# Two tiles' ranks per step in steps 2 to 5, chosen rows gathered at step 8, feed forward stage in steps 10 to 28

## The chip, the cores and the metric

The kernel runs on one core of a Trainium2 chip. The metric is device time in microseconds (us), the median of several executions. Before the change it is 1736.74 us, the median of three (1729.13 to 1737.16). One execution was taken by the hardware profiler: 1734.38 us, of which 1732.6 are its span. The core has TensorE (PE, with its weight loads PEld), VectorE (DVE), ScalarE (ACT), GpSimd (POOL) and SyncE (SP), which here only issues transfers.

## The reference

Eight sequences of 1024 tokens go through one block: an embedding table with 64 adapted rows, a state space layer and a feed forward layer that only 128 of the 1024 tokens of a sequence take (the 128 with the highest router logit). Cut to what matters:

```
h   = W_adapted[x]                                   # 8 x 1024 x 512
p   = layernorm(h) @ Wx                              # B (128), C (128), delta_bias (32)
d   = softplus(delta_bias[..., :, None] + B[..., None, :])     # 32 heads x 128 states
hst = exp(d_t * A) * hst + d_t * d_t                 # scan over the 1024 tokens
h   = h + ((hs . C) + xg * Dp) * sigmoid(...) @ Wo
xn  = layernorm(h); logits = xn @ Wr + br
tokens, weights = top_k(logits, 128)                 # per sequence
out = h; out[tokens] += (softmax(weights) * (gelu(xn[tokens] @ W1 + b1) @ W2 + b2)
```

W1 is 512 x 2048, W2 is 2048 x 512; all of it is float32.

## The kernel before, in words

A pass b runs over the 32 heads of sequence b, one head a step (h = 0 to 31). While the scan of sequence b runs, the same pass prepares sequence b + 1 ("pre": layernorm, projections, gate; eight tiles of 128 tokens, one every three steps), finishes sequence b - 1 ("post": gate, Wo product, second layernorm, router logit, one tile every three steps) and runs the selection and the feed forward stage ("ffn") of sequence b - 2. So passes 2 to 6 have all four parts, passes 0 and 1 no ffn, pass 7 no pre. After the last scan come a pass 8 (post of the last sequence, ffn of the last but one) and a pass 9 (ffn of the last sequence alone).

Each engine has one instruction queue that is worked off in order; within a step the order is written out in the function `one` of that engine, and engines wait on each other's semaphores. What hangs together around the change:

- ACT works a head in four operations of 1024 columns: exp (L498, the first of a step), square of the head before (L452), ln (L507), exp of the head before (L457). L498 waits for `ps_z`, which PE writes (L632, `next_z`) one step earlier; PE's L632 for head h + 1 waits for ACT's L498 of head h.
- DVE scans a head (L907), two steps behind. In step 5 (and 11, 17, 31) its last part is the layernorm statistics of two tiles (L978, L981); ACT waits for them in the same step (L563).
- The selection is `router` on DVE. In step 2 the maximum of the logits (L868), then for each of the eight token tiles a rank (L876, 1024 columns: how many logits are greater), which step by the table `RANKS` (L58). In `SUM_STEP` the ranks under 128 are marked and their weights summed (L880, L883, L885), and PE sums over partitions (L726, waits for L885). One step later DVE writes one-hot rows (L889) and weights (L893, L895), and PE multiplies them into the slot list (L731). Another step later DVE copies the indices (L899, L900).
- In `FX_STEP` (`SUM_STEP` + 3) POOL gathers the chosen rows (L428); a step later PE transposes them (L737) and ACT copies them (L587).
- The feed forward stage has 16 weight chunks of 512 KB in four buffers. Chunks 0 to 7 are W1, two in every other step (L751, 16 matmuls a step), with ACT's copy a step later (L554) and one gelu of 2048 columns with two table loads (L590, L591) after the last. Chunks 8 to 15 are W2, one a step (L758). `chunk_step` (L62) gives the step, counted from `FX_STEP`. DVE adds the bias (L1049) and scales (L1052) after the last chunk.
- PE's other work in a step: transposes of a pre tile (L662, L670, L672), the Wx product (L613 into ps_p), the Wg product (L613 into ps_t, L704), transposes of a post tile (L686) and its Wo product (L613 into ps_b), and in steps 4g + 2 and 4g + 3 half a contraction of the states with C (L643, waits for the scan of the last head of the group before).
- The pre parts end in step 25, the last post product stands in step 28. In steps 29 to 31 PE has only the heads and contractions.

Of the kernel before, what the change touches and what calls it, by code (L numbers as in the profile page):

```python
# [54 lines left out]

WO_STEP = 6

RANKS = {2: (0, 1), 3: (1, 2), 4: (2, 3), 5: (3, 4), 6: (4, 5), 7: (5, 6), 8: (6, 8)}  # L58
SUM_STEP = 8
FX_STEP = SUM_STEP + 3  # L60

def chunk_step(c):  # L62
# [4 lines left out]
def build(nc, ids, W, delta_t, train_row, train_col, Wx, Wg, bg, Wo, A_t, Dp, Wr, br, W1, b1_t, W2, b2, out):  # L67
# [7 lines left out]
    with ctx:  # L75
# [132 lines left out]
        def wait(eng, s, value):  # L208

            if value > 0:  # L210
                eng.wait_ge(s, value)
# [388 lines left out]
        def _(pe):  # L600
# [16 lines left out]
            def one(b, pre=False, ssm=False, before=False, post=False, ffn=False):  # L617
# [33 lines left out]
                for h in range(H):  # L651
# [61 lines left out]
                    if ffn:  # L713
                        if h < 2:
# [4 lines left out]
                            else:  # L719
                                wait(pe, s_lr, 2 * (b - 2) + 1)  # L720
                            pe.matmul(ps_f[:, :], ones[:, :], one_hot[:, 4 * h:4 * h + 4, :], start=True, stop=True)\
                              .then_inc(s_lb, 1)
                        if h == SUM_STEP:
                            wait(pe, s_es, b - 1)
                            wait(pe, s_lr, 2 * (b - 1))
                            pe.matmul(ps_f[:, 0:1], ones[:, :], weigh[:, 3, 0:1], start=True, stop=True).then_inc(s_zs, 1)  # L726
                        if h == SUM_STEP + 1:
                            wait(pe, s_rv, b - 1)
# [36 lines left out]
        def _(dve):  # L765
# [90 lines left out]
            def router(b, step, count):  # L856

                def chain(ins):
                    count[0] += 1
                    ins.then_inc(s_r, 1)  # L860

                def chained():
                    dve.wait_ge(s_r, links + CHAIN * b + count[0])

                flat = logit_row[:, :, :].rearrange("p k n -> p (k n)")
                if step == 2:
# [3 lines left out]
                    dve.tensor_scalar(small[:, 2:3], small[:, 3:4], -1.0, None, ALU.mult).then_inc(s_rmax, 1)  # L870
                if step in RANKS:
                    junk = one_hot[:, :, :].rearrange("p t c -> p (t c)")
                    for t in range(*RANKS[step]):
                        low = L - P - P * t
                        chained()
                        chain(dve.scalar_tensor_tensor(junk, flat, logit[:, t:t + 1], ahead[:, low:low + L], ALU.subtract, ALU.is_gt,  # L876
                                                       accum_out=rank[:, 5, t:t + 1]))
                if step == SUM_STEP:
                    chained()
# [5 lines left out]
                    dve.tensor_reduce(weigh[:, 3, 0:1], weigh[:, 2, :], axis=AX.X, op=ALU.add).then_inc(s_es, 1)  # L885
                if step == SUM_STEP + 1:

# [8 lines left out]
                    chain(dve.tensor_scalar(token_no[:, :], token_no[:, :], float(L), None, ALU.add))  # L896
                if step == SUM_STEP + 2:
                    dve.wait_ge(s_sl, b + 1)
# [193 lines left out]
```

## Time and profile before

| what | us |
|---|---|
| median of three | 1736.74 |
| profiled execution, its own time | 1734.38 |
| its span | 1732.6 |
| DVE busy | 1389.8 (80%) |
| ACT busy | 1351.9 (78%) |
| PE busy | 1327.2 (77%) |
| POOL busy | 654.5 (38%) |

How to read it: three engines are near 80% of the span, none at 100%, so each is the limit somewhere. Which one, and in which steps, is read from stretches of one pass. The five passes with all parts (2 to 6) are alike; pass 5 runs from 1004.60 us (L498 of its step 0) to 1197.80 us and stands for them. The starts of L498 are the clock of the steps.

### The profile page before, as it was taken

Reading aid. Unit: us, or ns where it says so; the run is one execution under the profiler, and the core shown is the slowest. Engines: PE = TensorE matmul, PEld = TensorE weight load, DVE = VectorE, ACT = ScalarE, POOL = GpSimd, SP = SyncE. Lnnn points to the kernel's source line nnn. Section 1 sums busy time; section 2 is a strip of 40 time slices with the busy share of each in tenths; the row PEclk is TensorE's granted clock in tenths of the full one; section 3 lists DMA queues with packets and bytes.
Section 4 is the critical chain, followed back from the end, with each engine's and each line's share of the span. In section 5 each row is a group of like instructions: output and inputs, shape, how many; then the busy total and the mean of one; then the engine's idle time right before and its main releaser. Section 6 shows DMA issues by size and latency. Waiting matters only on the chain.

```text
span 1732.6 us, 25305 instructions
## 1 busy us (share of the span) xinstructions
PE 1327.2 (77%) x9282; PEld 923.3 (53%) x9282; DVE 1389.8 (80%) x1758; ACT 1351.9 (78%) x1921; POOL 654.5 (38%) x427
## 2 busy tenths in 40 slices
PE   1877757885798968986798868986798856776846
PEld 0645534663567536763576536853576425535624
DVE  6537778999997889978997889878997888797430
ACT  0469999998889988998899978987899886981201
POOL 3323024534543454334544363534443232324300
PEclk9978878997889978997899969997899967886968
DMA  4322113333336442654336443553354432534734
GB/s 131 114 92 68 49 61 108 119 122 129 122 98 201 158 127 83 215 153 149 110 113 201 144 147 97 187 169 129 114 158 154 132 100 70 169 130 149 249 105 139
DMA packets 140670, 228.04 MB, mean 132 GB/s; under 512 B 18240, under 2 KB 51520, under 8 KB 140516
## 3 DMA queue, kind: packets, MB, share of 16 engines
q1 hardware_dynamic: 128436, 205.02, 36.1%
q0 software_dynamic: 12080, 21.15, 4.7%
q8 instruction: 74, 1.21, 0.3%
q14 instruction: 80, 0.66, 0.1%
HBM read 156.74 MB, written 86.11 MB: 140 GB/s over the span
## 4 chain that ended last, share of the span: by engine, by line
DVE 36%; PE 25%; ACT 23%; issue 12%; DMA 2%; SPq 1%; POOL 0%; DVEq 0%; ACTq 0%; POOLq 0%
DVE states L907 14%; ACT u L498 5%; DVE one_hot L876 5%; ACT u L457 5%; ACT states L452 4%; PE ps_f L751 4%; PE ps_b L613 4%; PE ps_t L613 4%; PE ps_p L613 3%; PE ps_z L632 2%; PE ps_f L758 2%; DVE picked L932 2%; PE ps_y L643 2%; ACT u L507 2%; DVE y L937 1%
## 5 line engine op out<-in xcount | busy, mean ns | idle before, releaser
L907 DVE TENSOR_TENSOR_SCAN states<-u,states 128x1024 f32<-128x1024 f32 x256 | 632.3, 2470 | 26.8 <-ACT u L457 26.3
L632 PE MATMUL ps_z<-db_parts,head_sel 64*128 64x512 f32 x512 | 146.3, 568 | 194.9 <-ACT u L498 162.7
L457 ACT ACTIVATE u<-u,a_t 128x1024 f32<-128x1024 f32 x256 | 293.3, 1146 | 0.3
L498 ACT ACTIVATE u<-ps_z 128x1024 f32<-128x1024 f32 x256 | 260.3, 1017 | 40.9 <-PE ps_z L632 34.7
L507 ACT ACTIVATE u<-u 128x1024 f32<-128x1024 f32 x256 | 270.1, 1055 | 0.3
L452 ACT ACTIVATE states<-u 128x1024 f32<-128x1024 f32 x256 | 270.2, 1055 | 0.0
L412 POOL TENSOR_TENSOR q_xd<-q_xd,y 128x512 f32<-128x512 f32 x56 | 91.2, 1629 | 439.9 <-DMA q_xd<-skip 413.5
L632 PEld LDWEIGHTS ps_z<-db_parts,head_sel 64*128 64x128 f32 x512 | 53.8, 207 | 289.3 <-ACT u L498 210.6
L643 PE MATMUL ps_y<-states,b_and_c 128*32 128x128 f32 x4096 | 163.6, 309 | 42.5 <-DVE picked L932 28.6
L402 POOL TENSOR_TENSOR xn<-xn,dp_row 128x512 f32<-128x512 f32 x64 | 101.2, 1582 | 244.3 <-PE ps_x L662 244.0
L643 PEld LDWEIGHTS ps_y<-states,b_and_c 128*32 128x32 f32 x4096 | 122.4, 123 | 90.1 <-issue 63.5
L420 POOL TENSOR_TENSOR q_h<-q_h,x 128x512 f32<-128x512 f32 x60 | 98.2, 1637 | 125.5 <-DVE x L1011 125.4
L384 POOL DMA_INDIRECT emb<-adapted,row_i x64 | 98.4, 1537 | 100.6 <-DMA emb<-W,id_i 79.1
L758 PE MATMUL ps_f<-ffn_w,hid 128*128 128x512 f32 x256 | 126.4, 625 | 5.7 <-ACT hid L590 4.5
L951 DVE TENSOR_TENSOR xt_lo<-ps_x,xt_hi 128x512 fp32r<-128x512 f32 x64 | 44.1, 688 | 103.5 <-ACT xt_hi L518 103.4
L751 PE MATMUL ps_f<-fxt,ffn_w 128*128 128x128 f32 x1024 | 122.1, 278 | 5.1 <-ACT hid L554 4.0
L751 PEld LDWEIGHTS ps_f<-fxt,ffn_w 128*128 128x128 f32 x1024 | 119.4, 194 | 8.9 <-issue 7.8
L613 PE MATMUL ps_t<-wg_hi,xt_hi 128*128 128x512 f32 x256 | 116.8, 456 | 0.0
L613 PE MATMUL ps_b<-wo_hi,yt_hi 128*128 128x512 f32 x240 | 106.0, 442 | 8.7 <-DVE yt_lo L958 8.6
L416 POOL TENSOR_TENSOR q_gate<-q_gate,q_xd 128x512 f32<-128x512 f32 x56 | 107.2, 1914 | 11.4 <-DMA q_gate<-gates 4.3
L613 PE MATMUL ps_t<-wg_hi,xt_lo 128*128 128x512 f32 x256 | 109.4, 427 | 0.0
L613 PE MATMUL ps_t<-wg_lo,xt_hi 128*128 128x512 f32 x256 | 107.8, 421 | 0.0
(182 smaller groups left out, 2802.7 us busy)
## 6 DMA issues: line engine op xcount, KB each, us to landing
ffn_w<-W SPq DMA_DIRECT2D x128, 512.0 KB, 4.7
embedded<-emb SPq DMA_DIRECT2D x64, 256.0 KB, 3.4
skip<-xn SPq DMA_DIRECT2D x64, 256.0 KB, 2.9
gates<-gate SPq DMA_DIRECT2D x64, 256.0 KB, 2.2
q_gate<-gates SPq DMA_DIRECT2D x64, 256.0 KB, 4.5
normed<-x SPq DMA_DIRECT2D x64, 256.0 KB, 4.4
q_h<-embedded SPq DMA_DIRECT2D x60, 256.0 KB, 2.9
out<-q_h SPq DMA_DIRECT2D x60, 256.0 KB, 2.6
```

The lines of the kernel that those rows point to most:

```text
L402: pool.tensor_tensor(xn[:, t % 2, :], xn[:, t % 2, :], dp_row[:, :], ALU.mult).then_inc(s_xd, 1)
L416: pool.tensor_tensor(q_gate[:, t % 2, :], q_gate[:, t % 2, :], xd_rows(t, b), ALU.mult).then_inc(s_yf, 1)
L452: act.activation(x[:, h // GROUP % 2, h % GROUP, :], u[:, i % RING, :], ACT.Square).then_inc(s_xa, 1)
L457: act.activation(u[:, i % RING, :], u[:, i % RING, :], ACT.Exp, scale=a_t[:, h:h + 1]).then_inc(s_a, 1)
L498: act.activation(now, z, ACT.Exp).then_inc(s_zr, 1)
L507: act.activation(now, now, ACT.Ln, bias=1.0).then_inc(s_d, 1)
L613: last = pe.matmul(psum, lhs[:, k, :], rhs[:, k, :], start=(k == 0 and j == 0), stop=(k == KC - 1 and j == 2 and not more))
L632: pe.matmul(ps_z[:, half, :], head_sel[low:low + 2 * H, h:h + 1].broadcast_to([2 * H, P]), db_parts[low:low + 2 * H, :], start=False, stop ...
L643: last = pe.matmul(ps_y[BLK * q:BLK * q + BLK, P * j:P * j + P], cs[c % 2][:, BLK * k:BLK * k + BLK], x[:, g % 2, :, BLK * k:BLK * k + BLK ...
L751: last = pe.matmul(ps_f[:, col:col + P], w[:, k, P * f:P * f + P], fxt[:, k, :], start=(k == 0), stop=(k == KC - 1))
L758: last = pe.matmul(ps_f[:, :], hid[:, f, :], w[:, j, :], start=(f == 0), stop=(f == FT - 1))
L907: dve.tensor_tensor_scan(s, u[:, i % RING, :], s, 0.0, ALU.mult, ALU.add).then_inc(s_scan, 1)
```

## The change

The ranks of two tiles are computed in each of steps 2 to 5, where one tile a step was ranked in steps 2 to 7 and two in step 8. `SUM_STEP` goes from 8 to 5, and with it everything that is counted from it: `FX_STEP` from 11 to 8, W1 from steps 13, 15, 17, 19 to 10, 12, 14, 16, the gelu from step 20 to 17, W2 from steps 21 to 28 to steps 18 to 25, the bias from step 29 to 26, the scatter from 31 to 28. SP's weight loads and PE's and ACT's parts move with them. No instruction is added or taken away.

```diff
-RANKS = {2: (0, 1), 3: (1, 2), 4: (2, 3), 5: (3, 4), 6: (4, 5), 7: (5, 6), 8: (6, 8)}
-SUM_STEP = 8
+RANKS = {2: (0, 2), 3: (2, 4), 4: (4, 6), 5: (6, 8)}
+SUM_STEP = 5
 FX_STEP = SUM_STEP + 3
```

DVE, first pass with a selection, steps 3 to 6, the order before (L876 is a rank, L907 a scan, L981 the statistics that ACT waits for in step 5, L965 stands only in a branch that is not taken here):

```order
L876 SCALAR_TENSOR_TENSOR one_hot,rank<-logit_row,logit,ahead 128x1024
...
L907 SCALAR_TENSOR_TENSOR states<-u,states 128x1024
...
L876 SCALAR_TENSOR_TENSOR one_hot,rank<-logit_row,logit,ahead 128x1024
...
L907 SCALAR_TENSOR_TENSOR states<-u,states 128x1024
...
L876 SCALAR_TENSOR_TENSOR one_hot,rank<-logit_row,logit,ahead 128x1024
L978 BN_STATS stats<-emb 128x6 x2
L981 BN_AGGR mv<-stats 128x2 x2
...
L907 SCALAR_TENSOR_TENSOR states<-u,states 128x1024
...
L876 SCALAR_TENSOR_TENSOR one_hot,rank<-logit_row,logit,ahead 128x1024
```

One rank stands between two scans, and four have been done when the statistics come.

And after, DVE in the same steps:

```order
L876 SCALAR_TENSOR_TENSOR one_hot,rank<-logit_row,logit,ahead 128x1024 x2
...
L907 SCALAR_TENSOR_TENSOR states<-u,states 128x1024
...
L876 SCALAR_TENSOR_TENSOR one_hot,rank<-logit_row,logit,ahead 128x1024 x2
...
L907 SCALAR_TENSOR_TENSOR states<-u,states 128x1024
...
L876 SCALAR_TENSOR_TENSOR one_hot,rank<-logit_row,logit,ahead 128x1024 x2
L880 TENSOR_SCALAR weigh<-rank 128x8
...
L885 TENSOR_REDUCE weigh<-weigh 128x1
L978 BN_STATS stats<-emb 128x6 x2
L981 BN_AGGR mv<-stats 128x2 x2
...
L907 SCALAR_TENSOR_TENSOR states<-u,states 128x1024
...
L889 TENSOR_SCALAR one_hot<-slot_iota,rank 128x128 x8
```

In step 2 a second rank stands behind the first as well. Four more ranks, the marking and the sum (L880 to L885) now stand ahead of L978 and L981 of step 5; the one-hot rows (L889) stand behind the scan that follows.

PE, same pass, from the end of step 25 to step 28, the order before (L758 is W2, L643 half a contraction, L632 the next head's ps_z, L691 a flag):

```order
L613 MATMUL ps_b<-wo_lo,yt_hi 128x512
L758 MATMUL ps_f<-ffn_w,hid 128x512 x2
L643 MATMUL ps_y<-states,b_and_c 32x128 x16
L632 MATMUL ps_z<-db_parts,head_sel 128x512 x2
L758 MATMUL ps_f<-ffn_w,hid 128x512 x2
L632 MATMUL ps_z<-db_parts,head_sel 128x512 x2
L686 MATMUL ps_b<-ident,q_gate 128x128 x4
L691 MATMUL ps_p<-unsafe,ones 1x2
L643 MATMUL ps_y<-states,b_and_c 32x128 x16
L758 MATMUL ps_f<-ffn_w,hid 128x512 x2
L632 MATMUL ps_z<-db_parts,head_sel 128x512 x2
```

A W2 chunk stands at the end of each step here.

And after, PE in the same steps:

```order
L613 MATMUL ps_b<-wo_lo,yt_hi 128x512
L758 MATMUL ps_f<-ffn_w,hid 128x512 x2
L643 MATMUL ps_y<-states,b_and_c 32x128 x16
L632 MATMUL ps_z<-db_parts,head_sel 128x512 x4
L686 MATMUL ps_b<-ident,q_gate 128x128 x4
L691 MATMUL ps_p<-unsafe,ones 1x2
L643 MATMUL ps_y<-states,b_and_c 32x128 x16
L632 MATMUL ps_z<-db_parts,head_sel 128x512 x2
L613 MATMUL ps_b<-wo_hi,yt_hi 128x512
```

The W2 chunks of steps 26, 27 and 28 are gone from here (the one ahead of L643 is now the last); they stand in steps 18, 19 and 20, behind the Wg, Wo and Wx products. The same happens at the other end: L726 and L731 stand in steps 5 and 6, L737 in step 9, and W1 begins in step 10.

## Rows read from the trace of the kernel before

**Rows 1.** The page, part 1: busy us (share of the span) xinstructions.

```profile
PE 1327.2 (77%) x9282; PEld 923.3 (53%) x9282; DVE 1389.8 (80%) x1758; ACT 1351.9 (78%) x1921; POOL 654.5 (38%) x427
```

**Rows 2.** Windows: stretch, length, busy (x) PE, PEld, DVE, ACT, POOL; PEclk, DMA, GB/s.

```profile
265.80:429.50 163.70, 125.19 (x974) 87.43 (x974) 154.29 (x176) 156.79 (x217) 77.19 (x46) 0.90 0.36 118
1004.60:1197.80 193.20, 162.01 (x1160) 113.27 (x1160) 170.89 (x214) 168.64 (x240) 82.92 (x53) 0.88 0.46 145
```

**Rows 3.** Windows: stretches of pass 5, and steps 10 to 26 of pass 1.

```profile
1014.00:1062.40 48.40, 38.22 (x258) 27.61 (x257) 47.59 (x65) 41.11 (x57) 22.88 (x15) 0.80 0.31 104
1057.20:1167.80 110.60, 104.06 (x771) 77.51 (x770) 93.94 (x124) 99.37 (x151) 43.12 (x29) 0.95 0.50 158
1061.00:1167.80 106.80, 100.48 (x760) 74.45 (x759) 90.21 (x117) 96.98 (x146) 43.12 (x29) 0.97 0.52 164
311.10:400.20 89.10, 71.86 (x560) 51.04 (x551) 87.34 (x104) 86.89 (x126) 45.73 (x27) 0.98 0.39 126
```

**Rows 4.** Groups and line view of L876: count, busy us, mean ns; min/median/max.

```profile
L876 DVE SCALAR_TENSOR_TENSOR one_hot<-logit_row,logit,ahead 128x1024 f32<-128x1024 f32 x64 | 101.8, 1591 | 0.6
L876 DVE DVE_READ_ACCUMULATOR one_hot<-logit_row,logit,ahead 128x1 f32 x64 | 5.1, 79 | 0.0
L876 DVE SCALAR_TENSOR_TENSOR one_hot<-logit_row,logit,ahead x64: 1251/1285/2246, 442.8 to 1668.9; 128x1024 f32<-128x1024 f32 x64
```

**Rows 5.** Timeline of ACT, pass 5, steps 5 to 10: start, length, [idle before].

```profile
1037.36 0.29 ACT L563 ACTIVATE rstd<-mv,small 128x2 f32<-128x2 f32 x1 [3.88 <-DVE mv L981]
...
1037.80 1.01 ACT L498 ACTIVATE u<-ps_z 128x1024 f32<-128x1024 f32 x1
...
1052.69 1.02 ACT L498 ACTIVATE u<-ps_z 128x1024 f32<-128x1024 f32 x1
...
1060.98 1.01 ACT L498 ACTIVATE u<-ps_z 128x1024 f32<-128x1024 f32 x1
```

**Rows 6.** Timeline of DVE, pass 5: a rank, and the marking and sum.

```profile
1023.03 2.02 DVE L876 SCALAR_TENSOR_TENSOR one_hot<-logit_row,logit,ahead 128x1024 f32<-128x1024 f32 x1
...
1055.71 0.17 DVE L880 TENSOR_SCALAR weigh<-rank 128x8 f32<-128x8 f32 x1
...
1056.18 0.16 DVE L885 TENSOR_REDUCE weigh<-weigh 128x1 f32<-128x8 f32 x1
```

**Rows 7.** Timeline of PE, pass 5: sum, slots, after the gelu, W2.

```profile
1056.40 0.38 PE L726 MATMUL ps_f<-weigh,ones 128*128 128x1 f32 x2 [3.72 <-DVE weigh L885]
1056.71 0.49 PE L632 MATMUL ps_z<-db_parts,head_sel 64*128 64x512 f32 x2
...
1062.77 1.95 PE L731 MATMUL ps_f<-slot_rhs,one_hot 128*128 128x4 f32 x16
...
1132.91 0.80 PE L632 MATMUL ps_z<-db_parts,head_sel 64*128 64x512 f32 x2 [4.58 <-ACT u L498]
...
1164.44 1.88 PE L758 MATMUL ps_f<-ffn_w,hid 128*128 128x512 f32 x4
1166.25 1.08 PE L643 MATMUL ps_y<-states,b_and_c 128*32 128x128 f32 x32
...
1167.68 1.98 PE L758 MATMUL ps_f<-ffn_w,hid 128*128 128x512 f32 x4
```

**Rows 8.** Timeline of POOL beside the rank at 1023.03.

```profile
1021.92 2.05 POOL L412 TENSOR_TENSOR q_xd<-q_xd,y 128x512 f32<-128x512 f32 x1 [3.42 <-DMA q_xd<-skip]
1024.11 2.07 POOL L416 TENSOR_TENSOR q_gate<-q_gate,q_xd 128x512 f32<-128x512 f32 x1
```

**Rows 9.** Pass 7: its window, and PE's wait for the sum.

```profile
1387.90:1560.30 172.40, 117.30 (x890) 76.86 (x890) 151.88 (x169) 141.96 (x176) 51.32 (x28) 0.75 0.36 116
...
1434.59 0.59 PE L726 MATMUL ps_f<-weigh,ones 128*128 128x1 f32 x2 [6.18 <-DVE weigh L885]
```

**Rows 10.** Timeline of DVE at the end of pass 8.

```profile
1641.79 0.21 DVE L1020 TENSOR_SCALAR logit<-dot,small 128x1 f32<-128x1 f32 x1
1651.29 0.69 DVE L1049 TENSOR_TENSOR fx<-ps_f,b_row 128x512 f32<-128x512 f32 x1 [9.29 <-PE ps_f L758]
```

## The prediction

> **What bounds the kernel now.** The page says 80%, 78% and 77% for DVE, ACT and PE [rows 1]: no engine is the limit throughout, so I read one full pass in stretches. The start of ACT's L498 is the clock of the steps. First the whole passes: pass 1, which has no selection and no feed forward, takes 163.70 us, pass 5 takes 193.20 [rows 2]. Five passes (2 to 6) are like pass 5, so a microsecond in such a pass counts five times.
>
> Then the windows inside pass 5 [rows 3]. From 1014.00 to 1062.40 (end of step 1 to the beginning of step 10) DVE is busy for 47.59 of 48.40 us: the ranks lie here, and DVE is the bound. From 1057.20 to 1167.80 (PE's z for step 10 to its z for step 27) PE is busy for 104.06 of 110.60 us, DVE for 93.94 and ACT for 99.37. Of PE's idle 6.54 us, 4.58 are one wait, behind the gelu and its two table loads [rows 7]. So the feed forward stretch is PE's.
>
> The timelines say where the two bounds are felt. In step 5 ACT has finished its head and waits 3.88 us for DVE's statistics (L563 for L981) before it can begin step 6 at 1037.80 [rows 5]. That is the place where DVE's queue sets ACT's clock: whatever is put ahead of L981 on DVE moves step 6 one for one. In step 8 PE stands for 3.72 us at L726 for the sum of the weights, and z for step 10, queued behind it, ends only at 1057.20 [rows 7]; step 10 begins at 1060.98, 8.3 us after step 9 at 1052.69 [rows 5].
>
> **The change, first part: the ranks (steps 2 to 10).** Number and size of instructions stay; they move. Before, four ranks stand ahead of step 5's statistics (steps 2, 3, 4, 5); after, all eight and the marking and sum. A rank costs 1.591 us and 0.079 for its accumulator, 1.67 on the mean over 64 [rows 4]; marking to sum runs from 1055.71 to 1056.34, 0.63 us [rows 6]. ACT's step 6 begins later by 4 x 1.67 + 0.63 = 7.3 us. DVE was already the last there and has no idle time to take it from, so nothing hides this. Queued behind ACT's waiting L563 is the whole of step 6, and PE's z for step 7 behind that.
>
> What comes back: from step 6 on DVE has no ranks. From 1037.80 to 1052.69 ACT ran steps 6, 7 and 8 at its own pace (14.89 us) and keeps it. Then z for step 10 had to wait for the sum: it ended 19.4 us after the start of step 6. With the sum long done it needs only L498 of step 9 (1.02) and its own 0.49 [rows 5, 7], 14.89 + 1.02 + 0.49 = 16.4. That is 3.0 back. Against this PE now has the slot product L731 (1.95 us, rows 7) inside this piece; PE is idle for 10.2 us of the first window [rows 3], so most of it is covered: between 3.0 and 1.05 back, I take 2.7, nearer to ACT's pace. Net +4.6 us a pass. Bounds: the four ranks at the smallest or largest duration seen (1.251 and 2.246, each with 0.079) make 5.3 or 9.3 of the 6.7, so with the other term the net lies between +2.9 and +8.9.
>
> A rank is long when POOL works beside it: the one at 1023.03 took 2.02 us, against a median of 1.285, and had begun under a POOL operation that ended at 1023.97; POOL's next one, begun at 1024.11, took 2.07 [rows 4, 6, 8]. The Trainium skill (SBUF — State Buffer, SBUF: two separate sides) says that a DVE operation with two SBUF inputs and a GpSimd operation share a port pair by an exclusive lock, and the later one stands until the other is through. By that rule a rank could lose up to the whole 2.05 us of such an operation; four ranks would then cost up to 13.3 us where the mean row gives 6.7. This trace agrees in kind but has no rank above 2.246.
>
> **Second part: the feed forward stage (steps 9 to 27).** All its work keeps its distance to `FX_STEP`, and three steps are exactly one tile's period, so ACT's copies and the gelu meet the same pre and post work as before. What changes is which steps PE has to itself. W2 chunks of 1.88 us stood in steps 21 to 28: five ahead of z for step 27, three behind it (one of them at 1167.68), in steps where pre work has ended and PE waits for ACT [rows 7]. Those three cost nothing. In steps 18 to 25 all eight stand ahead of z for step 27, among Wx, Wg and Wo products. PE's work between z for step 10 and z for step 27 becomes 104.06 - 1.95 (slot product, now earlier) + 3 x 1.88 = 107.75 us. The gelu's wait of 4.58 stays, but the half contraction of step 18 (1.08) can run in it: 3.5. Sum 111.25, against 110.60: +0.65; with the other 1.96 us of idle kept, +2.6. The idle before was partly PE waiting for ACT in steps without chunks, which now have W1; I take +0.7. From below, rival 1. The chosen rows are ready in time: DVE's copies of the indices stand in step 7, POOL has little there, and PE's transposes stand at the end of step 9. SP's weight loads keep their distance to the chunks. SP's wait for the gather in step 11 goes, which relieves only POOL's loads.
>
> Together +5.3 us a pass, times five, 26.5 us.
>
> **Pass 7 and the tail.** In pass 7 DVE is busy for 151.88 of 172.40 us and PE for 117.30, and PE waits 6.18 us for the sum [rows 9]. The delay by ranks is the same, but the chunks that then come three steps earlier fall on a PE with room: I take 0, between -5 and +5 (about one such wait). In pass 8 the last logit is there at 1641.79 + 0.21 while the feed forward of sequence 6 ends 9.29 us later [rows 10]; begun earlier it could end up to 9 us sooner, but the last tiles' post work is pushed back by the ranks that DVE does first, so -3, between -9 and +5. Pass 9 has one chain only, and ranks stand back to back in it either way: 0.
>
> Sum: 26.5 + 0 - 3 = +23.5. Against the profiled execution's own time, 1734.4, that gives **1758 us**. The median of the runs shown is 1736.7, 2.3 higher and inside their spread (1729 to 1737), so I don't add it.
>
> **Rivals.**
> 1. *Faster: the stage lands in holes.* Steps 10 to 26 take 106.80 us in pass 5 and 89.10 in pass 1; ACT's work grew by 96.98 - 86.89 = 10.1 [rows 3], so 7.6 us are waits where a chunk and a half contraction, or a chunk and a late DVE, fell together. The contractions have a period of four steps and are met differently now. If all that goes, a pass is 4.6 - 7.6 = -3.0, in all -15 - 3: 1716 us. Against it stands PE's row, 94% busy. The Trainium skill (Perfetto Trace Analysis, Identifying the Most-Contended Engine) warns that matmul busy time is no good measure of headroom and names weight load busy time instead; here that is 70% (74.45 of 106.80) and would speak for this rival. 13%.
> 2. *No change: the delay is paid back.* DVE's work up to step 10 is the same sum in another order; if steps 9 to 12 give the whole 4.6 back, 5 x 0.7 - 3 leaves 1735 us. For it: step 10 begins 8.3 us after step 9, more than its own work. Against it: after step 6 ACT sets the pace, and it can't run faster than 14.89 for three steps. 17%.
> 3. *Much slower: the cover of three W2 chunks is lost in full.* If PE gets none of its idle time filled, 3 x 1.88 = 5.64 stands where I put 0.7: 5 x (4.6 + 5.64) - 3 = +48, 1783 us. It decides from the point where PE has a backlog in steps 18 to 26 all through. 12%.
>
> **How the numbers follow.** My forecast has 58%. About 0.5%, 9 us, is what can be told from no change here. Rival 1 alone is faster by more: with a little of the forecast's low side, 0.14. Same is rival 2 and the low end of the forecast, 0.19. Slower is the rest, 0.67. The range: the low end with all lower bounds (5 x (2.9 - 0.7) - 5 - 3 = +3) and some of rival 2 gives 1732, the high end is rival 3, 1784.
>
> **What would show it.** Right: ACT's L563 of step 5 in a full pass waits about 11 us and step 6 begins 7 us later against step 2, while L726 no longer stands 3.7 us ahead of a late z; from z for step 10 to z for step 27 about 111 us. Passes 2 to 6 at 198 us. Wrong, first part: step 6 not later, or the start of step 10 as early as before. Wrong, second part: that stretch at 105 us or less (rival 1) or above 115 (rival 3).

## The result, and the profile after

The changed kernel takes 1755.95 us, the median of four runs (1750.28 to 1761.38), where the kernel before takes 1736.95 us on the same chip (four runs). The ratio is 1.011, with a 95% interval of 1.0073 to 1.0148: 1.1% slower. The forecast was 1758 us. The profiled execution took 1755.96 us, 1754.2 of them span, 21.6 more than before.

The page's busy times stand where they stood [rows 1]: no work was added, so the time went into waits.

```profile
PE 1329.2 (76%) x9282; PEld 930.9 (53%) x9282; DVE 1395.1 (80%) x1758; ACT 1350.3 (77%) x1921; POOL 641.0 (37%) x427
```

The windows of the changed kernel (stretch, length, busy (x) of PE, PEld, DVE, ACT, POOL; PEclk, DMA share, GB/s). The first is pass 5 whole, against 193.20 us before [rows 2]. The second runs from the start of step 2 to about z for step 10. The third and fourth are steps 6 to 9 of pass 5 and of pass 3. The fifth is a part of step 5 of pass 5 that ends where PE begins to wait for the sum. The last runs from z for step 10 to z for step 27.

```profile
1014.50:1212.50 198.00, 165.06 (x1160) 115.86 (x1160) 172.11 (x214) 168.63 (x241) 80.33 (x52) 0.86 0.44 142
1024.00:1075.00 51.00, 38.09 (x245) 28.07 (x238) 46.97 (x66) 35.79 (x47) 25.24 (x16) 0.73 0.29 99
1054.80:1079.50 24.70, 24.27 (x163) 17.59 (x158) 20.40 (x32) 22.02 (x33) 7.03 (x6) 0.79 0.28 93
665.20:687.10 21.90, 21.46 (x162) 15.87 (x158) 20.32 (x32) 21.68 (x33) 6.26 (x6) 0.91 0.33 101
1044.80:1049.50 4.70, 3.52 (x12) 3.17 (x12) 4.70 (x5) 0.67 (x1) 3.29 (x3) 0.50 0.61 202
1074.50:1183.60 109.10, 105.07 (x766) 76.03 (x764) 92.20 (x108) 100.75 (x153) 41.83 (x27) 0.97 0.51 164
```

To be seen: in steps 6 to 9 PE is busy for 24.27 of 24.70 us and 21.46 of 21.90 us, so after the change PE sets these steps. The granted clock was 0.79 in the one and 0.91 in the other, means over time at the 1.2 and at the 2.4 GHz level; PE's matmuls are the same, and the 2.8 us between the two lengths are 2.8 us of its busy time. In step 5 the clock is at the 1.2 GHz level (0.50) before PE begins to wait for the sum. The last stretch has 109.10 us and 105.07 of PE, against 110.60 and 104.06 before [rows 3].

The timeline of ACT (start, length, what it is, idle before and its releaser), pass 5: the wait in step 5 and the starts of steps 6, 9 and 10.

```profile
1054.38 0.30 ACT L563 ACTIVATE rstd<-mv,small 128x2 f32<-128x2 f32 x1 [8.91 <-DVE mv L981]
...
1054.82 1.00 ACT L498 ACTIVATE u<-ps_z 128x1024 f32<-128x1024 f32 x1
...
1072.25 1.03 ACT L498 ACTIVATE u<-ps_z 128x1024 f32<-128x1024 f32 x1 [1.17 <-PE ps_z L632]
...
1079.49 1.02 ACT L498 ACTIVATE u<-ps_z 128x1024 f32<-128x1024 f32 x1
```

The wait of step 5 was 3.88 us before [rows 5] and is 8.91 us now. Step 9 now has to wait for PE's z. The timeline of PE, pass 5: the sum in step 5, z for step 10, the first z after the gelu, the last half contraction and z for step 27.

```profile
1052.99 0.59 PE L726 MATMUL ps_f<-weigh,ones 128*128 128x1 f32 x2 [3.44 <-DVE weigh L885]
...
1074.06 0.49 PE L632 MATMUL ps_z<-db_parts,head_sel 64*128 64x512 f32 x2
...
1131.95 0.79 PE L632 MATMUL ps_z<-db_parts,head_sel 64*128 64x512 f32 x2 [4.03 <-ACT u L498]
...
1182.10 1.08 PE L643 MATMUL ps_y<-states,b_and_c 128*32 128x128 f32 x32
...
1183.11 0.49 PE L632 MATMUL ps_z<-db_parts,head_sel 64*128 64x512 f32 x2
```

The wait for the sum, 3.72 us in step 8 before [rows 7], has not gone: it is 3.44 us in step 5.

Five pieces of a full pass, worked out from the starts of L498 and the ends of L632 in each trace, as means over passes 2 to 6, in us. The last two columns are pass 7 up to its last scan, and from there to the issue of the last scatter; about 5.4 us to the end of the span come on top. "Again" is a second profiled execution of the same kernel (experiments below).

| kernel | steps 0, 1 | steps 2 to 5 | step 6 to z of 10 | z of 10 to z of 27 | z of 27 to next pass | pass | pass 7 | tail |
|---|---|---|---|---|---|---|---|---|
| before | 10.42 | 22.39 | 19.83 | 109.54 | 29.51 | 191.69 | 172.4 | 166.9 |
| before, again | 10.56 | 22.67 | 19.78 | 109.77 | 29.50 | 192.27 | 171.5 | 167.8 |
| changed | 9.82 | 30.15 | 18.58 | 109.02 | 28.67 | 196.25 | 167.3 | 172.0 |
| changed, again | 10.19 | 30.16 | 19.39 | 109.15 | 28.69 | 197.58 | 167.2 | 172.0 |

So the loss is +4.6 us a pass, five times 4.56 = 22.8, and it all comes from steps 2 to 5 (+7.8). Pass 7 and the tail cancel (-5.1 and +5.1): together they take 339.3 us in both kernels. Ahead of pass 0 the changed kernel was 1.6 us quicker and passes 0 and 1 took 0.3 more, which makes up the 21.6.

### The profile page after: what moved, and what is told of

It is laid out like the page before. It is cut to its first block, busy times and chain, and to the rows that moved or that the text cites. A ratio compares the mean times of both kernels' runs of the same rounds, so it can differ in the third digit from the quotient of the medians.

```text
span 1754.2 us, 25305 instructions
## 1 busy us (share of the span) xinstructions
PE 1329.2 (76%) x9282; PEld 930.9 (53%) x9282; DVE 1395.1 (80%) x1758; ACT 1350.3 (77%) x1921; POOL 641.0 (37%) x427
## 4 chain that ended last, share of the span: by engine, by line
PE 39%; DVE 26%; ACT 23%; issue 10%; DMA 1%; SPq 0%; DVEq 0%; ACTq 0%; POOLq 0%; POOL 0%
DVE states L907 9%; PE ps_b L613 7%; PE ps_t L613 7%; ACT u L498 5%; ACT u L457 5%; DVE one_hot L876 4%; PE ps_f L758 4%; PE ps_f L751 4%; ACT states L452 4%; PE ps_p L613 4%; PE ps_z L632 3%; PE ps_y L643 2%; PE ps_b L686 2%; ACT u L507 1%; DVE picked L932 1%
## 5 line engine op out<-in xcount | busy, mean ns | idle before, releaser
L907 DVE TENSOR_TENSOR_SCAN states<-u,states 128x1024 f32<-128x1024 f32 x256 | 626.0, 2445 | 21.3 <-ACT u L457 21.1
L632 PE MATMUL ps_z<-db_parts,head_sel 64*128 64x512 f32 x512 | 145.5, 565 | 205.0 <-ACT u L498 168.9
L498 ACT ACTIVATE u<-ps_z 128x1024 f32<-128x1024 f32 x256 | 260.1, 1016 | 47.5 <-PE ps_z L632 44.0
L412 POOL TENSOR_TENSOR q_xd<-q_xd,y 128x512 f32<-128x512 f32 x56 | 98.8, 1764 | 436.3 <-DMA q_xd<-skip 374.3
L632 PEld LDWEIGHTS ps_z<-db_parts,head_sel 64*128 64x128 f32 x512 | 53.6, 206 | 293.2 <-ACT u L498 207.1
L643 PE MATMUL ps_y<-states,b_and_c 128*32 128x128 f32 x4096 | 167.9, 315 | 43.4 <-DVE picked L932 30.6
L402 POOL TENSOR_TENSOR xn<-xn,dp_row 128x512 f32<-128x512 f32 x64 | 107.8, 1684 | 243.3 <-PE ps_x L662 242.9
L643 PEld LDWEIGHTS ps_y<-states,b_and_c 128*32 128x32 f32 x4096 | 126.2, 126 | 91.6 <-issue 48.5
L758 PE MATMUL ps_f<-ffn_w,hid 128*128 128x512 f32 x256 | 124.9, 618 | 5.1 <-ACT hid L590 5.1
L384 POOL DMA_INDIRECT emb<-adapted,row_i x64 | 77.2, 1206 | 103.8 <-DMA emb<-W,id_i 82.8
L613 PE MATMUL ps_p<-wx_hi,xt_hi 128*128 128x320 f32 x256 | 95.7, 374 | 24.3 <-DVE xt_lo L951 24.3
```

Source lines behind the costliest of these rows:

```text
L402: pool.tensor_tensor(xn[:, t % 2, :], xn[:, t % 2, :], dp_row[:, :], ALU.mult).then_inc(s_xd, 1)
L412: pool.tensor_tensor(g, g, y[:, (b - 1) % 2, t, :].unsqueeze(2).broadcast_to([P, H, HD]), ALU.add).then_inc(s_ym, 1)
L498: act.activation(now, z, ACT.Exp).then_inc(s_zr, 1)
L613: last = pe.matmul(psum, lhs[:, k, :], rhs[:, k, :], start=(k == 0 and j == 0), stop=(k == KC - 1 and j == 2 and not more))
L632: pe.matmul(ps_z[:, half, :], head_sel[low:low + 2 * H, h:h + 1].broadcast_to([2 * H, P]), db_parts[low:low + 2 * H, :], start=False, stop ...
L643: last = pe.matmul(ps_y[BLK * q:BLK * q + BLK, P * j:P * j + P], cs[c % 2][:, BLK * k:BLK * k + BLK], x[:, g % 2, :, BLK * k:BLK * k + BLK ...
```

## The experiments

**The ranks alone.** Ranks as changed, sum and feed forward stage at their old steps:

```diff
-SUM_STEP = 5
+SUM_STEP = 8
```

> The ranks as in the changed kernel (two tiles in each of steps 2 to 5), but the marking, the sum and all the feed forward work at their old steps (SUM_STEP stays 8). Theory (the loss is made by DVE work that now stands ahead of the statistics of step 5): step 6 of a full pass begins 6.7 us later than before, some 1 to 3 us come back by step 10, the feed forward stretch is as before; about +4 us a pass, 1753 to 1760 us. Rival (the loss comes from the feed forward work that left steps 26 to 28): nothing is lost here, 1735 to 1740 us.

Measured: 1761.62 us (1757.85 to 1764.02), ratio 1.0131 (1.0103 to 1.0159), a little above the range. Pass 5, ACT's wait in step 5 and PE's for the sum:

```profile
1060.26 0.29 ACT L563 ACTIVATE rstd<-mv,small 128x2 f32<-128x2 f32 x1 [8.25 <-DVE mv L981]
...
1076.70 0.38 PE L726 MATMUL ps_f<-weigh,ones 128*128 128x1 f32 x2 [1.22 <-DVE weigh L885]
```

The rival falls: with the feed forward stage where it was, the whole loss is there. A pass takes 197.36 us (+5.7). Steps 2 to 5 take 29.18 us (+6.8, four ranks). Step 6 to z of step 10 takes 16.8 to 16.9 in each of the five passes, the 3.0 back of the prediction's ACT pace: the slot product is not in this piece here. Against the expectation, the stretch from there to z of step 27 is not as before but 111.17 us (+1.6). In pass 6, where it is longest (113.45), the granted clock was 0.74 over its first 20 us, against 0.91 in the kernel before; that the clock makes the 1.6 us was not tested.

**The sum early, the feed forward stage at its old steps.**

```diff
-FX_STEP = SUM_STEP + 3
+FX_STEP = 11
```

> Ranks, marking, sum and slots as in the changed kernel, but the gather and the feed forward stage at their old steps (FX_STEP 11). Theory: all of the first part (step 6 later by 7.3 to 7.8 us), and no gain or loss in the second beyond the slot product that has left it (-2 us a pass): 1750 to 1758 us, level with the changed kernel. Rival (the shift of the feed forward stage costs as much as the ranks): 1740 to 1745 us, clearly below the changed kernel.

Measured: 1762.89 us (1762.33 to 1765.88), ratio 1.0141 (1.0118 to 1.0164): above both. In the passes the theory holds (29.50 for steps 2 to 5, 19.09 to z of 10, 107.22 from there to z of 27, so the slot product's 1.95 has left the last; a pass is 196.23, as in the changed kernel); what neither expected is the tail, 179.6 us. Against this kernel the shift of the feed forward stage costs 1.8 us between the two z (109.02 against 107.22) and gives 1.1 back in the end of the pass (28.67 against 29.73), where DVE's L1049 and L1052 no longer stand, and 7.6 in the tail. So over a full pass the shift of the feed forward stage costs nothing, and the loss is made by the ranks and the sum.

**W2 at its old steps.** The changed kernel, W2 in steps 21 to 28:

```diff
-    return FX_STEP + 2 + 2 * (c // 2) if c < HALF else FX_STEP + 2 + c
+    return FX_STEP + 2 + 2 * (c // 2) if c < HALF else FX_STEP + 5 + c
```

> The changed kernel, but the eight W2 chunks stay at steps 21 to 28, so three steps lie between the gelu and the first of them. Theory (PE is the bound from step 10 to step 27, and three chunks lie ahead of z for step 27 that were free before): that stretch shrinks by up to 3 x 1.88 = 5.6 us a pass, down to what ACT allows: 1730 to 1742 us. Rival (the chunks filled idle time of PE in the new steps): 1754 to 1758 us as the changed kernel.

Measured: 1753.46 us (1751.60 to 1754.78), ratio 1.0084 (1.0061 to 1.0108): as a whole just below the rival's range and not to be told from the changed kernel (1750.28 to 1761.38), in its stretch as the theory has it. Pass 5, PE: the first W2 chunk, z for step 27, and a chunk behind it:

```profile
1151.20 1.12 PE L758 MATMUL ps_f<-ffn_w,hid 128*128 128x512 f32 x2
...
1178.44 0.49 PE L632 MATMUL ps_z<-db_parts,head_sel 64*128 64x512 f32 x2
...
1178.86 1.55 PE L758 MATMUL ps_f<-ffn_w,hid 128*128 128x512 f32 x3
```

From z of step 10 to z of step 27 it is 104.99 us, 4.0 less than in the changed kernel, for three chunks of 1.88 (5.6 us): the cover of steps 26 to 28 was worth 4.0 us a pass. Little of it reaches the end: a pass is 194.44 (-1.8), since steps 0, 1, 6 to 9 and 31 each took some of it, and the tail grows by 9.9 us to 181.9. In pass 8 nothing fills the three steps between gelu and W2: the first W2 matmul begins 10.2 us after the gelu's end, where it was 0.2 in the changed kernel.

This run and the one before it have W2 in the same steps; they differ in the gather, W1 and the gelu, which stand three steps earlier here. Their stretches take 104.99 and 107.22 us, with the same PE busy time (99.8 and 99.9), so moving that part alone won 2.2 us a pass, nearly all of it idle time of PE. From z of 10 to z of 27 the change is therefore three terms: -2.3 for the sum and slot product that left (109.54 to 107.22), -2.2 for W1 and gelu in their new steps, +4.0 for the W2 chunks.

**The statistics first.** In step 5 of the changed kernel DVE does L978 and L981 ahead of the ranks:

```diff
-                    if ffn:
-                        router(b - 2, h, count)
                     for p in range(TILES // 2):
                         c = due(b, h, gather_step(p) + 5)
...
                                 dve.bn_aggr(mv[:, (2 * p + j) % 4, :], stats[:, (2 * p + j) % 4, :]).then_inc(s_mv, 1)
+                    if ffn:
+                        router(b - 2, h, count)
```

> The changed kernel, but in step 5 DVE does the statistics that ACT waits for (L978, L981) ahead of the two ranks, the marking and the sum of that step. Theory: step 6 of a full pass begins 2 x 1.67 + 0.63 = 4.0 us earlier than in the changed kernel, part of it given back by step 10 since the ranks are still to be done and PE waits for the sum: 1738 to 1748 us. Rival (DVE's total work up to step 10 is the bound, wherever the statistics stand): 1753 to 1758 us, no change.

Measured: 1746.86 us (1744.42 to 1747.94), ratio 1.0053 (1.0035 to 1.0071); against the changed kernel half of the loss is gone. The same two waits:

```profile
1047.77 0.29 ACT L563 ACTIVATE rstd<-mv,small 128x2 f32<-128x2 f32 x1 [4.07 <-DVE mv L979]
...
1051.74 0.59 PE L726 MATMUL ps_f<-weigh,ones 128*128 128x1 f32 x2 [3.98 <-DVE weigh L885]
```

ACT's wait falls from 8.91 to 4.07 us. Steps 2 to 5 take 25.45 us, 4.7 less; 2.6 come back as a later z of step 10 (21.23 against 18.58), because PE still waits for the sum. That is the mechanism by itself: nothing changed but what stands ahead of L981. Over a full pass, 194.25 us, 2.0 of the 4.6 us are won back.

**The same edit in the kernel before.** `router` is called behind L981 there too:

> The kernel before, with step 5's statistics ahead of that step's one rank on DVE. Theory (ACT's wait in step 5 follows what stands ahead of L981): step 6 begins 1.7 us earlier than before in a full pass, but DVE is busy without a gap up to step 10, so z for step 10 comes only 0 to 0.5 us earlier: 1733 to 1738 us. Rival (what is won in step 5 stays): 1.7 us a pass, 1729 us or less.

Measured: 1735.33 us (1731.31 to 1739.16), ratio 0.9986 (0.9967 to 1.0004), no change that can be told.

```profile
1035.69 0.29 ACT L563 ACTIVATE rstd<-mv,small 128x2 f32<-128x2 f32 x1 [2.69 <-DVE mv L979]
...
1055.73 0.59 PE L726 MATMUL ps_f<-weigh,ones 128*128 128x1 f32 x2 [5.03 <-DVE weigh L885]
```

ACT's wait is 2.69 instead of 3.88 [rows 5], PE's for the sum 5.03 instead of 3.72 [rows 7]: steps 2 to 5 are 1.8 us shorter and the next piece 0.7, the one after it 0.5 longer. So what one rank behind the statistics wins is mostly paid back in the pieces that follow.

**The old steps in the tail.** The changed kernel in passes 2 to 7, the old ranks, sum and chunk steps in passes 8 and 9:

```diff
+def late(b):
+
+    return 3 if b >= B else 0
...
-def chunk_step(c):
+def chunk_step(c, b):
```

> The changed kernel in passes 2 to 7, the old steps for ranks, sum and feed forward in passes 8 and 9, after the last scan. Theory (in pass 8 the ranks that DVE does first hold up the first tiles of the last post part, which then end after the W2 chunks would): the time from the last scan to the end falls from 172 us back to about 167, the whole to 1750 us. Rival (the tail is longer because pass 7 leaves more undone): 172 us as in the changed kernel, the whole 1755 us.

Measured: 1759.06 us (1750.31 to 1761.67), ratio 1.0105 (1.0060 to 1.0150). The theory falls. The first tile's L958 stands at 18.0 us after the last scan again, as before (27.8 in the changed kernel), and yet the tail takes 175.0 us. Tiles 5 to 8 and the W1 chunks drift apart from the kernel before one after the other (the eighth L958 at 79.8 against 72.5 us). The rival expected 172 and isn't shown by it either. Its steps 6 to 9, which are those of the changed kernel, take 24.4 to 24.9 us in passes 2, 4 and 6 at a granted clock of 0.78 to 0.80, and 21.9 us in passes 3 and 5 at 0.91.

**Chunks under cover, in the kernel before.** W2 of passes 2 to 7 in other steps (`chunk_step` takes b; pass 8 as it was):

```diff
+W2_STEPS = (21, 23, 24, 26, 26, 27, 27, 28)
...
+    if c >= HALF and b < B:
+        return W2_STEPS[c - HALF]
```

> The kernel before, with the W2 chunks of passes 2 to 7 in steps 21, 23, 24, 26, 26, 27, 27, 28 in place of 21 to 28: three instead of five stand ahead of z for step 27. Theory (each chunk of 1.88 us that stands ahead of it costs a pass most of its length; three chunks taken out of it had been worth 4.0 us a pass in the kernel with W2 at the old steps): -2.5 to -3.8 us a pass, 1718 to 1727 us. Rival (ACT or the weights' transfers set these steps): 1735 to 1740 us.

Measured: 1733.15 us (1726.16 to 1738.99), ratio 0.9980 (0.9961 to 0.9998), between the two. The stretch to z of step 27 is 106.30 us, 3.2 less for two chunks (3.8 us); behind it 1.7 us are lost again (31.25 from there to the next pass), 1.0 of them in steps 29 and 31. So a pass is 189.81 us, 1.9 less, short of the 2.5 to 3.8 expected. The profiled execution was the fastest of the ten (1726.16 us).

**The same in the changed kernel, with the statistics first.** Both edits above, put into the changed kernel:

> The changed kernel with step 5's statistics ahead of the ranks, and the W2 chunks of passes 2 to 7 in steps 21, 23, 24, 26, 26, 27, 27, 28 (in pass 8 as in the changed kernel). Theory: the two terms are separate and add up, -2 us a pass from the statistics, -4 to -6 us a pass from W2: 1755 - 30 to - 40, 1715 to 1727 us. Rival (the two terms share their idle time): 1735 to 1745 us.

Measured: 1733.19 us (1731.68 to 1735.56), ratio 0.9979 (0.9964 to 0.9995). A pass takes 190.40 us, 5.9 less than changed, just short of the 6 to 8 us of the theory. Steps 2 to 5 (24.93) and the stretch between the z (101.62) win 12.6 us, and step 6 to z of 10 (21.82), the end of the pass (31.48) and steps 0 and 1 (10.54) give half of them back. Pass 7 (170.2) and the tail (173.9) lose 4.8 us more, once, and neither range holds.

**Both kernels once more.**

> The kernel before, unchanged, profiled once more. Both theories on the tail (its order of work sets it; or the state in which pass 7 leaves the queues sets it) expect 166 to 168 us from the last scan to the end and about 110 us from z of step 10 to z of step 27; if the tail moves by 3 us or more here, differences of that size in the tail are no finding.

> The changed kernel, unchanged, profiled once more. If the granted clock in step 6 makes the 2.7 us by which passes 2, 5 and 6 differ from 3 and 4 between the start of step 6 and z for step 10, these 2.7 us appear again, in whichever passes show the low clock there, and in no others. Rival (passes 2, 5 and 6 have something else in common): the same passes again, with the same clock or without it. The tail again 172 us, or within 3 us of it.

Measured: 1735.48 and 1762.57 us; the pieces are in the table above. The tail repeats within 0.9 us before and exactly after, so its 5 us are a finding. In the changed kernel's second execution pass 3 is one of the long ones, pass 4 is not; windows of steps 6 to 9, pass 3 and pass 4:

```profile
669.00:693.70 24.70, 24.27 (x162) 17.64 (x155) 21.09 (x32) 21.99 (x32) 6.74 (x6) 0.79 0.28 93
866.00:888.10 22.10, 21.66 (x161) 16.00 (x154) 20.53 (x32) 21.63 (x32) 7.22 (x6) 0.89 0.31 103
```

The clock theory holds: 24.70 us at a granted clock of 0.79, 22.10 at 0.89, and no longer quite the same passes. Together with the first execution: three of five passes with the lower clock, then four of five (2.6 us each). Passes 2, 5 and 6 are long in both, but in the kernel with the old tail steps pass 5 is a short one and pass 4 a long one, each with its clock. Step 6 to z of 10 makes 0.8 of the 1.3 us a pass by which these two executions differ.

**Both edits in the kernel before.** Statistics first and `W2_STEPS` together:

> The kernel before with both edits: step 5's statistics ahead of its rank, and the W2 chunks of passes 2 to 7 in steps 21, 23, 24, 26, 26, 27, 27, 28. Theory (the two are in different stretches and add up, -0.3 and -1.9 us a pass): 1728 to 1733 us, faster than the kernel before by 0.3% to 0.5%. Rival (what the cover frees is lost at the end of the pass): 1735 to 1738 us.

Measured: 1723.06 us (1718.90 to 1727.04), ratio 0.9923 (0.9906 to 0.9940): 0.8% faster than the kernel before and the fastest here, better than either theory. Pass 5: ACT's wait in step 5, and the chunks of steps 26 and 27, two in each:

```profile
1024.42 0.30 ACT L567 ACTIVATE rstd<-mv,small 128x2 f32<-128x2 f32 x1 [2.75 <-DVE mv L983]
...
1150.74 3.70 PE L762 MATMUL ps_f<-ffn_w,hid 128*128 128x512 f32 x8
...
1156.41 3.70 PE L762 MATMUL ps_f<-ffn_w,hid 128*128 128x512 f32 x8
```

A pass takes 188.46 us, 3.2 less than before, where the two edits alone gave 0.3 and 1.9; 0.9 of the 1.1 us more lie between z of 10 and z of 27 (105.92). The profiled execution was the fastest of the six (1718.90 us), but the medians say the same: 13.9 us less, where the edits alone gave 2.4 and 4.6. Why they give more together isn't settled.

## Why the prediction was right, and where its steps were off

The time came out as forecast, and so did its cause, the ranks ahead of L981. That the forecast of 1758 us is only 2 us off is in part luck, since errors of either sign cancel: the first part cost 1.9 us a pass more than the sum has it, the second part 1.2 less, other steps 1.4 less that the sum had at nothing, and pass 7 with the tail 0 in place of -3. Worked through in its own order:

- **Step 6 begins 7.3 us later.** Measured +7.76 as the mean of five passes (22.39 to 30.15), and the wait at L563 8.91 us instead of about 11: ACT itself arrives later, since in step 4 it waits for PE's transposes (L662), which need DVE's normalised tile (L987), and that one comes later behind the ranks: step 4 grew by 2.5 us. The end of the wait is what counts, and that was right. A rank's mean hardly moved (1.598 and 0.080 us against 1.591 and 0.079, rows 4), so the ranks' bounds were not needed. The sign that L726 would no longer stand 3.7 us failed: it waits 3.44 us, now in step 5.
- **2.7 us come back by z of step 10.** Too much: 1.25 in one execution, 0.39 in the other. The wrong step is "ACT keeps its own pace". It does in the kernel with ranks alone (16.84 us, the 3.0 back). With the slot product inside, PE is idle for only 0.43 of the 24.70 us of steps 6 to 9 and sets their length, and in most passes it is at the 1.2 GHz level for a part of them. Of the 10.2 us of idle on PE by which the prediction covers the slot product, only 4.8 us lay between step 6 and z of step 10, and 3.72 of these were the wait for the sum. The first part is thus +6.5 and +7.1 us, each execution against its like, not +4.6; both lie inside the stated bounds.
- **z of step 10 to z of step 27: +0.7.** Measured -0.5 and -0.6. The three chunks do cost what PE has to do for them: taking them out again gave 4.0 us. The mis-sized term is PE's busy time, 107.75 us by the sum and 105.07 in the trace (idle came to 4.03 us, near the sum's 3.5). A part that the sum left out is the clock. In the kernel before, PE came out of its 3.72 us wait for the sum directly into the Wg product of step 9; the window of 5.6 us behind it, first of before:

```profile
1057.20:1062.80 5.60, 5.38 (x20) 4.06 (x18) 5.50 (x18) 4.19 (x8) 0.00 (x0) 0.70 0.12 47
```

and of the changed kernel:

```profile
1074.50:1080.10 5.60, 5.60 (x57) 4.17 (x56) 4.88 (x6) 5.16 (x10) 0.00 (x0) 1.00 0.12 47
```

The granted clock was 0.70 and is 1.00. So time at the 1.2 GHz level left this stretch, while in steps 6 to 9 there is such time in the changed kernel. There it isn't the wait for the sum that brought the clock down, as it was at 0.50 before that wait began (the row 1044.80:1049.50). PE's busy time in the Wx, Wg and Wo products of this stretch went from 50.23 to 48.38 us with the same 204 matmuls, 1.85 of the 2.7.
- **Not in the sum at all:** steps 0 and 1 and the end of the pass, 0.6 and 0.8 us shorter (0.4 and 0.8 in the second executions). The end goes with the feed forward stage, as the experiment with the early sum has it (1.1 us); that L1049 and L1052, gone from steps 29 to 31, make it was not tested by itself.
- **Pass 7 at 0, the tail at -3.** Measured -5.1 and +5.1, just beyond the ends of the ranges given, in opposite directions. The tail's reason in the prediction, that the feed forward stage could end sooner, has its condition in these rows of DVE at the end of pass 8: the last logit and the bias are now 1.88 us apart instead of 9.50 [rows 10], so the two did close up. Counted from the last scan both come later than before (the bias 95.9 us against 91.0), but counted from the start of pass 7 the bias comes at 263.2 us against 263.3: the end of this work did not move, and the last scan came 5.1 us earlier.

```profile
1670.82 0.21 DVE L1020 TENSOR_SCALAR logit<-dot,small 128x1 f32<-128x1 f32 x1
...
1672.70 0.69 DVE L1049 TENSOR_TENSOR fx<-ps_f,b_row 128x512 f32<-128x512 f32 x1 [1.66 <-PE ps_f L758]
```

The same is seen with the ranks alone (168.9 and 170.9 us for pass 7 and tail). That the ranks held up the first tiles was a guess that fell with its experiment. What sets the end of this work in passes 7 and 8 stays open.
- **Rival 1** (faster, 13%) had its mechanism in part: W1 and the gelu in their new steps won 2.2 of the 7.6 us a pass that it counted on, and the W2 chunks cost more than that. Seen by steps, 9, 10, 16, 18 and 20 became 1.3 to 4.1 us shorter, but 15 and 17 2.8 and 5.6 longer, the gelu's own time (now in 17, before in 20) among it. The Trainium skill (Perfetto Trace Analysis, Identifying the Most-Contended Engine), by which weight load busy time and not matmul busy time tells TensorE's headroom, pointed to this rival. The trace after shows PEld busy for 76.03 of 109.10 us while PE was busy for 105.07, and three chunks taken out (5.6 us) shortened the stretch by 4.0 us, so for the question of what sets this stretch matmul busy time was the better guide here. **Rival 2** fails, though steps 9 to 12 did give 4.0 us back: the delay had grown to 8.6 us by the start of step 9, was 7.3 at step 10 (56.2 us after the first exp of the pass on the mean before, 63.5 after, worked out from the starts of L498) and still 4.7 at step 13. **Rival 3** has its mechanism confirmed, at 4.0 of 5.6 us, but hidden by the sum and slot product that left the stretch and by what W1 and the gelu won.

## What to carry to other kernels

Ask of a moved operation not what it costs, but what stands behind it in its queue that another engine waits for: four more ranks and the sum ahead of two tiles' statistics (1.6 us, L978 and L981) made steps 2 to 5 7.8 us longer, and two of the ranks with the sum put behind them gave half of the loss back. Work of a bound engine (W2 on PE) is free only in steps where that engine waits; count the chunks that stand ahead of the point from which it waits (here z for step 27), and try them behind it. What is won in one stretch was partly lost in the next in every experiment here that won something, so compare pieces from one handover to the next, over all passes.

## What the runs showed of the hardware

The same 162 matmuls of steps 6 to 9 kept PE busy for 24.3 us at a granted clock of 0.79 and for 21.5 us at 0.91. A wait of 3.72 us on PE cost more than itself in the kernel before: the granted clock was 1.00 during it and 0.70 over the 5.6 us behind it. But the length of the wait does not decide which passes are the long ones: in the changed kernel PE waits 3.44 us for the sum both ahead of pass 3's steps 6 to 9 (clock 0.91) and ahead of pass 5's (0.79), and the clock was at 0.50 before either wait began. PE had been busy for 17.4 of the 29.9 us of steps 2 to 5 in the one and for 18.6 of 31.1 in the other. What decides it stays open. Which passes are long changes from one execution to the next (three of five, then four of five), and with it the time: 0.8 of the 1.3 us by which a pass differs (196.25 and 197.58 us) in two executions of one kernel.
